# Reordering the items inside the attention phases of a one-core cross-attention and mixture-of-experts kernel

## What was changed

The table `STEP` lists the same items in another order. It decides both the order within a step and the step to which an item belongs. Phase by phase the number of `S` items in the steps 0 to 12 was 1, 1, 2, 4, 3, 3, 3, 1, 2, 3, 1, 3, 5 and is 0, 2, 1, 4, 3, 4, 3, 2, 2, 2, 2, 2, 5. `LATE`, `LAST` and the prologue are not touched, and eight score items stand after `tm` in both.

```diff
 STEP = [
-    ["S", "p 0", "p 1", "0 xturn 0", "1 stat"],
-    ["v 0", "S", "0 xturn 1"],
+    ["p 0", "0 xturn 0", "p 1", "1 stat"],
+    ["S", "v 0", "S", "0 xturn 1"],
+    ["S"],
+    ["S", "S", "v 1", "S", "chi", "S"],
+    ["S", "S", "1 norm", "prev 8", "prev 9", "prev 10", "prev 11", "prev 12", "accout", "S", "0 xchi"],
+    ["S", "S", "f 0", "S", "S"],
+    ["S", "f 1", "S", "S"],
+    ["fhi", "S", "out", "V 0", "V 1", "S"],
+    ["S", "S", "0 xfc"],
     ["S", "S"],
-    ["S", "S", "v 1", "chi", "S", "S"],
-    ["S", "S", "S", "1 norm", "prev 8", "prev 9", "prev 10", "prev 11", "prev 12", "accout", "0 xchi"],
-    ["S", "S", "S"],
-    ["S", "f 0", "f 1", "S", "S"],
-    ["S", "out", "0 xfc", "fhi", "V 0", "V 1"],
+    ["1 xp", "S", "1 xres", "V 2", "V 3", "V 4", "V 5", "tm", "S"],
     ["S", "S"],
-    ["S", "S", "S"],
-    ["S", "1 xp", "1 xres", "V 2", "V 3", "V 4", "V 5", "tm"],
-    ["S", "S", "S"],
     ["S", "S", "V 6", "V 7", "S", "S", "S"],
 ]
```

## What the kernel has to compute

```python
def _L0_xattn_ref(ref_feat, sup_feat, W_fc, b_fc, W_q, b_q, W_k, b_k, W_v, b_v):
    sup = jax.nn.relu(sup_feat @ W_fc.T + b_fc)
    ref = jax.nn.relu(ref_feat @ W_fc.T + b_fc)
    q = (ref @ W_q.T + b_q).reshape(bs, N1, G, DG)
    k = (sup @ W_k.T + b_k).reshape(bs, -1, G, DG)
    aff = jnp.einsum('bqhd,bkhd->bhqk', q, k) * (1.0 / np.sqrt(DG))
    p = jax.nn.softmax(aff, axis=-1)
    out_h = jnp.einsum('bhqk,bkf->bhqf', p, sup)
    Wv = W_v.reshape(G, DG, FEAT)
    attn = jnp.einsum('bhqf,hjf->bqhj', out_h, Wv).reshape(bs, N1, FEAT) + b_v
    return ref + attn
...
x = x + _L0_xattn_ref(_layernorm(x, axis=-1), ctx_2048, ...)
x = x + _L0_ffn_ref(_layernorm(x, axis=-1), ...)
```

## The kernel as it stood

| what | value |
|---|---|
| time, median of 3 | 1211.37 us (1210.09 to 1212.45) |
| the profiled execution's own time, its span | 1210.09 us, 1208.3 us |
| TensorE busy | 1172.8 us (97%) |
| VectorE busy | 789.7 us (65%) |
| ScalarE busy | 730.4 us (60%) |
| GpSimd busy | 360.8 us (30%) |
| TensorE busy in 500 to 800 us | 299.81 of 300.00 us, granted clock 1.00 |
| VectorE, ScalarE busy in 500 to 800 us | 220.86 us, 211.80 us |
| row maxima on VectorE (`mx`<-`side`) | 1024 of them, 567 ns each |

### Profiler output for the unedited kernel

One profiled execution on the slowest core, in us unless ns is written; L12 is line 12 of the kernel. 1 busy time (PEld: TensorE's weight loads), 2 busy tenths in 40 slices (PEclk: granted clock), 3 DMA queues, 4 the chain that ended last, 5 costly groups with the idle time before them and its releaser, 6 DMA issues. The chain is left out here.

```text
span 1208.3 us, 23554 instructions
## 1 busy us (share of the span) xinstructions
PE 1172.8 (97%) x8418; PEld 902.0 (75%) x8418; DVE 789.7 (65%) x1682; ACT 730.4 (60%) x1409; POOL 360.8 (30%) x282
## 2 busy tenths in 40 slices
PE   7889999999999999999999999999998999999996
PEld 7767777777777777777777777776655887788885
DVE  5566776777777776777777677777853633444443
ACT  4447677667766776676777677666775322334342
POOL 2113233322333242323233223311110661233333
PEclk8989999999999999999999999999999999999999
DMA  5696666778768767677787676677442947933332
GB/s 151 198 256 182 186 184 179 197 217 219 215 219 246 209 199 214 192 219 226 209 233 202 181 220 179 170 200 159 98 138 77 412 144 286 359 62 63 54 58 35
DMA packets 162287, 224.95 MB, mean 186 GB/s; under 512 B 65583, under 2 KB 132023, under 8 KB 162174
## 3 DMA queue, kind: packets, MB, share of 16 engines
q1 hardware_dynamic: 147998, 191.12, 55.3%
q0 software_dynamic: 9216, 16.46, 6.4%
q10 hardware_dynamic: 4960, 15.86, 3.5%
HBM read 128.40 MB, written 93.58 MB: 184 GB/s over the span
## 5 line engine op out<-in xcount | busy, mean ns | idle before, releaser
L783 DVE TENSOR_REDUCE mx<-side 128x1 f32<-128x400 f32 (+2 forms) x1024 | 521.6, 567 | 159.7 <-PE side L506 154.0
L609 ACT ACTIVATE prob<-st 128x512 f32<-128x512 f32 (+1 forms) x832 | 438.1, 598 | 133.6 <-PE st L528 129.9
L528 PE MATMUL st<-qst,kst 97*128 97x512 f32 (+1 forms) x832 | 288.7, 419 | 7.2 <-DMA qst<-mrow 3.8
L506 PE MATMUL side<-kst,qst 96*128 96x400 f32 (+2 forms) x1024 | 281.8, 354 | 3.8 <-DMA qst<-q_at 1.8
L506 PEld LDWEIGHTS side<-kst,qst 96*128 96x128 f32 x1024 | 186.7, 189 | 51.0 <-issue 20.2
L538 PE MATMUL acc<-prob,v 128*32 128x256 f32 (+1 forms) x3328 | 208.1, 383 | 0.0
L528 PEld LDWEIGHTS st<-qst,kst 97*128 97x128 f32 (+1 forms) x832 | 144.3, 185 | 70.8 <-ACT prob L609 45.3
L538 PEld LDWEIGHTS acc<-prob,v 128*32 128x32 f32 (+1 forms) x3328 | 94.2, 109 | 79.8 <-issue 18.6
L816 POOL TENSOR_TENSOR clo<-raw,chi 128x768 fp32r<-128x768 f32 (+1 forms) x32 | 60.9, 1904 | 307.5 <-ACT chi L645 290.6
L1722 POOL DMA_INDIRECT out<-yg,rows_of x39 | 60.8, 1559 | 143.6 <-DMA out<-yg,rows_of 72.9
L822 POOL TENSOR_TENSOR flo<-fc,fhi 128x768 fp32r<-128x768 f32 (+1 forms) x26 | 49.9, 1920 | 171.5 <-ACT fhi L661 171.5
(11 more groups left out here) (198 smaller groups left out, 1669.5 us busy)
## 6 DMA issues: line engine op xcount, KB each, us to landing
kst<-parts_at SPq DMA_DIRECT2D x90, 400.2 KB, 6.0
parts_at<-parts SPq DMA_DIRECT2D x48, 384.0 KB, 6.7
wall<-w_at ACTq DMA_DIRECT2D x10, 1536.0 KB, 9.1
w_at<-piece_hi SPq DMA_DIRECT2D x27, 512.0 KB, 6.8
w_at<-piece SPq DMA_DIRECT2D x27, 512.0 KB, 6.0
v<-v_at SPq DMA_DIRECT2D x32, 408.0 KB
raw<-ctx_t SPq DMA_DIRECT2D x24, 384.0 KB, 6.0
piece<-gate_up SPq DMA_DIRECT2D x18, 512.0 KB, 5.3
```

Source lines behind the costliest of these rows:

```text
L506: pe.matmul(side[u.bank][:, 0:w], t.qst[0:96, pair, col * P:(col + 1) * P], t.kst[0:96, pair, o:o + w], start=True, stop=True).then_inc(si ...
L528: pe.matmul(st[n % ST_BANKS][0:rows, :], t.kst[0:97, GP * g + i, s * P:s * P + rows], t.qst[0:97, GP * g + i, :], start=True, stop=True).t ...
L609: act.activation(prob[0:rows, s, i * 2 * NQ:(i + 1) * 2 * NQ], st[(n + i) % ST_BANKS][0:rows, :], ACT.Exp, scale=float(DH) ** -0.5).then_i ...
L783: dve.tensor_reduce(mx[:, p % 2, hq, r:r + 1], side[u.bank][:, 0:ranges_of(p)[r][1]], AX.X, ALU.max)\
```

## A guess before measuring

TensorE's instruction stream was taken to set the time, with only its waits changeable: +0.19 - 0.1 = +0.09 us a phase, times 27 phases, +2.5 us, about 1214 us; range 1201 to 1226 us.

## Measured

The edit cost 1.8% of the run time.

The kernel after takes 1233.12 us (median of 4; 1231.84 to 1233.74), against 1211.55 us of the kernel before in the same runs: a ratio of 1.0178, 95% interval 1.0161 to 1.0196. That is 21.6 us slower. The forecast was 1214 us with a range up to 1226 us: the side was right, the forecast change was about an eighth of what came, and the time lies outside the range.

What follows compares the result with a forecast made beforehand.

Steps and rivals of the forecast that it cites:

- TensorE's stream bounds the phases: Window 500 to 800 us: TensorE is busy 299.81 of 300.00 us, so an order can change only its small waits.
- the wait at step 3: After the last product of "v 0": one score product fewer in step 2 grows the wait from about 0.35 to 0.54 us.
- the 0.35 us: Before the second product of step 3: time lost in the old order, 1.62 us after "v 0" against 1.27 us of products.
- step 4 saves 0.1 us: In step 4, one score product fewer is issued in a row, saving about 0.1 us a phase.
- the burst: Score products issued in a row at step 4: three took 0.65 us instead of 0.56.
- the wait of step 9: About 0.18 us at step 9, claimed to move to step 10 as step 7 grows and step 9 shrinks by one score product.
- 1.2 us a step: ScalarE's exponentials around steps 7 to 10: claimed to take 1.2 us a step and outlast both short steps.
- splitting `f 0` and `f 1`: Gives ScalarE a smoother load, but those long products already hid it; no term in the sum.
- The way to the other side: Spread projections and scores remove waits at steps 4 and 9 and on side banks: 8 us back, 1203 us; faster 0.37.

## Review

### Why the forecast had the side right and the size wrong

The forecast was +2.5 us (0.09 us times 27 is 2.4, which changes nothing), the measured loss 21.6 us. The main cause is settled by undoing parts: the new order takes small products away from the places where they kept TensorE busy while ScalarE freed a score bank, and puts three items of the x path where another engine is not ready for them. With two score products moved back to steps 9 and 11 the kernel took 1225.5 us instead of 1233.1; with the items of the x path moved back (and `fhi` with them, which brought nothing) 1224.3 us; with "v 0" alone put first in step 1 again, so that three instead of two score products follow it ahead of step 3, 1226.3 us; with all three 1212.0 us, the time of the kernel before (ratio 1.0006, interval 0.9997 to 1.0016). The three gains do not add up exactly: they are 7.6, 8.8 and 7 us by the times, each good to some 3 us, and 4.7, 7.9 and 4.2 us by the length of the 27 phases, where all three together give 19.7 us.

**Right: TensorE's stream bounds the phases, and only its waits can change.** The 27 reordered phases grew by 19.8 us and their waits, read from starts further apart than in the dense stream, by 19.9 us; the prologue grew by 1.0 us and the rest, feed-forward part included, by nothing.

**Right: the wait at step 3 grows by one score product, 0.19 us a phase.** That step forecast 27 times 0.19 = 5.1 us; the waits of step 3 went from 6.2 to 11.1 us. The time from the end of "v 0" to the second product of step 3 is a chain on ScalarE (copy `v 0` out, one exponential of 0.6 us) and was 1.43 us on average in both kernels; with fewer products queued in it, the rest is idle. Which score product matters was shown by a pair of runs: moving one from step 1 to step 2, both behind "v 0", left the wait between the two products of step 3 where it was (7.8 against 8.1 us over 27 phases), putting "v 0" first, so that three instead of two follow it, took it back (3.2 us). The Trainium skill says in PSUM — Partial Sum Buffer, section Engine vs sequencer instructions, that ScalarE's queue is strictly first in, first out and that matmuls start in program order; the traces here agree on the second, as the score products behind a waiting transposed-score product, which need none of its banks, started after it.

One thing in that step was off without harm: the 0.35 us that the forecast read came from one of two phases with an unusually long wait. Most phases lose 0.07 us there before and 0.26 us after. The growth was right, the level was not.

**Wrong: step 4 saves 0.1 us.** Three score products had taken 0.65 us instead of 0.56, and the forecast put that down to the burst. Two of them now take 0.46 us instead of 0.37: the 0.1 us stands between a score product and the value products behind it and does not depend on how many came before. The term stood at 2.7 us saved over 27 phases; steps 4 to 6 together lost 0.6 us.

**Wrong: the wait of step 9 only moves to step 10, at no net cost.** It did not move: the step ahead of it, step 8, has two score products in both orders, and steps 7 to 9 kept 9.7 of 10.9 us. Step 10 got a wait on top, as step 9 lost its third score product, and step 12 got one behind step 11, which the forecast had not looked at. The second transposed-score product of a step needs the bank that the first one of the step before filled. With three score products in between, the dense stream brings it there after 1.24 us (0.47 + 3 x 0.18 + 0.23), with two after 1.06 us, and in step 12 the bank came free after 1.14 us (median). In step 10 it took longer, 1.28 to 1.29 us in the groups 1 to 3: after two short steps ScalarE was behind. The forecast had ScalarE at 1.2 us a step and concluded that it outlasts the short steps anyway; its exponentials overlap, so two take 0.98 us, less than the 1.0 us of a step with three score products and more than the 0.82 us of one with two. So each score product taken away costs. With two score products moved back to steps 9 and 11 the kernel took 7.6 us less, its 27 phases 4.7 us less.

**Wrong by omission: the three items of the x path.** The forecast went through what each group of four phases has in common and never priced the items marked for one group. `xturn 0` reaches TensorE before VectorE has normalised its rows (3.5 us over the batches), `xfc` loads ScalarE with 0.84 us of copies right ahead of two short steps, and `xp` ahead of the last score product makes VectorE wait 2.33 us for ScalarE, which delays the maximum that `tm` turns. The step 10 waits of groups 0 and 1 were 0.79 and 0.62 us a phase against 0.31 and 0.33 in the others. With the three items moved back alone the kernel took 8.8 us less, its 27 phases 7.9 us less: the largest share, and it lies in two phases out of four.

**Right: splitting `f 0` and `f 1` brings nothing.** The kernel that keeps this split and undoes the waits above has the time of before.

**The way to the other side, a faster kernel at 1203 us, did not happen.** It rested on spread scores relieving VectorE and the side banks. The waits of steps 4 and 9 did not go, and a wait of TensorE for row maxima was hardly there to be relieved: over the whole kernel before, the weight loads of score products waited 3.3 us for one, in 9 places, and 3.6 us in the kernel after.

### What to carry to other kernels

In a dense stream of one engine, small independent products are cover, and their value depends on what stands in front: put them behind the item that starts a chain on another engine, and count the time from there to the instruction that needs the chain's end. Where a few buffers go round between two engines, two times bound the step: the time from filling a buffer to getting it back (1.14 us here), and the reader's own time for the step's buffers (0.98 us here); check each shortened step, and two short ones in a row, against both. And price the items that run in only some iterations with the same care: here about two fifths of the loss came from them (8.8 of 21.6 us by the times, 7.9 of 19.8 us by the phases).

### What the runs showed of the hardware

TensorE's mean granted clock was 0.987 to 0.992 in all runs, so none of this is a matter of clock. What I had not expected is how rigid the chain is: from the end of "v 0" to the second product of step 3 it took 1.335 to 1.340 us in 19 of 27 phases of every kernel here, with four different orders of the products in between. And each change from score products to value products, and from value products to the next kind, cost 0.09 to 0.11 us of stream (2.4 to 3.1 us over 27 phases): a value product started 0.27 us after a score product, where the next score product starts after 0.18 us, and what followed the value products started after 0.31 us, where the value products of one tile start 0.20 us after those of another.
